# Two one-column GpSimd additions instead of one between two gathers (attention, then a deformable convolution)

## The chip, the cores and the metric

The kernel runs on 1 core of one Trainium2 chip. The metric is the device time of one execution in microseconds (us); the time before is the median of 3 runs. PE is the matmul engine (TensorE), DVE the vector engine, ACT the scalar engine, POOL is GpSimd and SP the engine that issues the other DMAs.

## The reference, cut to what matters

Two layers on four images of 128 channels and 64x64 positions. The first is a group normalisation, an attention with 4 heads over all 4096 positions, a projection and the skip connection. The second is a modulated deformable convolution: a 3x3 convolution gives each position, for 9 taps and 8 groups of channels, two offsets and a mask; each tap then samples `feat_s` between four pixels at its own place, and the samples go through `W_dcn`.

```python
q, k, v = jnp.split(qkv, 3, axis=1)
attn = jax.nn.softmax(jnp.einsum('bhqd,bhkd->bhqk', q, k) * scale, axis=-1)
x = proj(attn @ v) + skip
om = conv2d(conv2d(concat([x, feat_up * 2]), W_off), W_om) + b_om
...
val = gather(y0, x0) * ((1 - ly) * (1 - lx)) + gather(y0, x0 + 1) * ((1 - ly) * lx) \
    + gather(y0 + 1, x0) * (ly * (1 - lx)) + gather(y0 + 1, x0 + 1) * (ly * lx)
out = relu(jnp.einsum('bgckhw,ogck->bohw', val * mask, w) + bias) + x
```

## The kernel before, in words

The work goes in 32 steps (`STEPS`), 8 to an image (a batch `b`), each of 512 queries (8 image rows). A step is a loop over 32 key tiles `kt`: PE makes the scores of a key tile into a small ring of PSUM banks, ACT takes their exponentials, PE weighs the values. Beside this the loop finds the row maxima of the next step's scores (PE, and DVE at L905); the last step of an image has no next step in its image, so it goes without them. The first step of an image finds its own maxima first.

Inside the same loop the deformable convolution of the step before runs in tiles of 128 positions (`SUB` = 4 to a step, so 128 tiles in all; tile number n belongs to step `r` and place `t` with n = 4r + t - 1). One of the nine taps is dense: it is made with matmuls. The other eight taps are picked: 8 taps x 8 groups = 64 gathers to a tile, in 4 parts of 16. A gather (L469) is an indirect DMA that POOL issues: for each of 128 positions it fetches one row of 64 numbers from a table of patches in HBM into `g`.

POOL's whole program is those gathers, in tile order. The part of a tile begins with one addition that carries the waits (`carry_waits`, L440): for part 0 on `idx_ready` (DVE has worked out where the tile's points lie, L1012), and for each part on `val_ready` (DVE is done with the same part of the tile before, so its place in `g` is free). Between two gathers stands an addition of one column of `carrier` (L465), whose result nothing reads but the semaphore `rested`.

DVE takes a part in `sample_part`: it waits for the part's 16 gathers, weighs them (L1035) and sums them (L1036, which frees the place in `g`). PE turns the result (L780), ACT copies it (L574), and after the fourth part PE multiplies by the weights (L768). The order on each engine is the order in which the code is written. A tile's part is sampled at odd `kt`, so in a full step a tile has 8 key tiles of time. After the last step of attention two more rounds of the loop (`STEPS` and `STEPS + 1`) have only the convolution: five tiles, 123 to 127, are gathered and sampled in them.

The constants `RUN` and `RESTS` say how many additions stand where:

```python
for j in range(CUTS[part] * GROUPS, CUTS[part + 1] * GROUPS):
    if j % RUN == 0:
        for r in range(1 if j == CUTS[part] * GROUPS else 0, RESTS):
            col = 2 + j // RUN * RESTS + r
            last = nc.gpsimd.tensor_tensor(carrier[:, col:col + 1], carrier[:, 0:1], carrier[:, 0:1],
                                           ALU.add)
        if j + RUN == PICKED * GROUPS:
            last.then_inc(rested, 1)
    nc.gpsimd.indirect_dma_start(
        out=g[:, j, :], out_offset=None, in_=patches[b],
```

Of the kernel before, what the change touches and what calls it, by code (L numbers as in the profile page):

```python
# [57 lines left out]
OUT_ROWS = (0, 3 * HD, HD, 2 * HD)  # L58
SUM_ROWS = (HD, 2 * HD, 0, 3 * HD)
USES_OM = SUB // 2  # L60
RUN, RESTS = 1, 1
STEP_COLS = SUB + 1
assert USES_KV % 2 == 0 and len(MAX_KT) == DOUBLES and KT_TILE == 2 * PARTS

# [1124 lines left out]
```

How the kernel before makes its waits and increments, by code:

```python
            def wait_free(self, eng, name):  # L310
                for k, slot in enumerate(self.slots(name)):
                    if positive(self.earlier(name, k)):
                        eng.wait_ge(ring_free[slot], self.earlier(name, k))
# [1 line left out]
            def wait_read(self, eng, name, ks=None):  # L315
                for k, slot in enumerate(self.slots(name)):
                    if ks is None or k in ks:
                        eng.wait_ge(ring_free[slot], self.earlier(name, k) + 1)
# [1 line left out]
            def wait_full(self, eng, name):  # L320
                eng.wait_ge(ring_full, self.fulls + (self.at[name][2] + 1))
# [43 lines left out]
            def __call__(self, instruction):  # L365
                instruction.then_inc(self.sem, 1)
                self.n += 1
                self.eng.wait_ge(self.sem, self.first + self.n)
# [19 lines left out]
        @block.sync  # L388
# [4 lines left out]
            def prepare(b):  # L393
                if positive(b):
                    sp.wait_ge(p_used, b * STEPS_B)
                sp.dma_start(xb.rearrange("p (s n) -> p s n", s=STEPS_B),
                             x[bass.ds(b * STEPS_B, STEPS_B), :, :].rearrange("s c n -> c s n")).then_inc(x_loaded, 16)
# [1 line left out]
            def load_query_tile(s):  # L400
                if positive(s):
                    sp.wait_ge(q_ready, s)
                sp.dma_start(xq[:, :], x[bass.ds(s, 1), :, :].rearrange("s c n -> c (s n)")).then_inc(xq_loaded, 16)
# [25 lines left out]
            walk(sp, prepare, step)
            sp.wait_ge(out_stored, 16 * STEPS)
```

## Time and profile before

| what | us or count |
|---|---|
| median of 3 runs | 15721.53 (15705.81 to 15764.61) |
| the profiled execution's own time | 15857.27 |
| its span, first to last instruction | 15855.5 |
| POOL busy | 9956.8 (63% of the span) |
| PE busy | 8445.2 (53%) |
| DVE busy | 6419.9 (40%) |
| ACT busy | 3585.3 (23%) |
| mean granted clock of PE | 0.735 of full speed |

The profiled execution is 0.9% longer than the median of the runs without a profile. Each engine's share is a mean over steps that have different limits, so no share by itself names the bound; the rows further down are for that.

### The profile page before, as it was taken

What the parts mean: (1) busy time and instruction counts of PE and PEld (TensorE: products, weight loads), DVE (VectorE), ACT (ScalarE), POOL (GpSimd) and SP (SyncE); (2) the same over time, 40 slices, a digit from 0 to 9 for tenths busy, and PEclk for the clock granted to TensorE, in tenths of its full rate; (3) what the DMA queues carried; (4) which work ended last, traced back from release to release, by engine and by line L of the source; (5) the groups of instructions that cost most, each with busy time, mean ns of one, the idle gap of its engine ahead of it and who ended that gap; (6) DMA issues with size and microseconds to landing.
All of it is one profiled execution on the core that took longest, in us unless ns stands there. A gap on an engine that the chain in (4) does not pass through costs nothing. (4 is left out here: it accounts for less than half of the span.)

```text
span 15855.5 us, 143096 instructions
## 1 busy us (share of the span) xinstructions
PE 8445.2 (53%) x47860; PEld 3982.9 (25%) x47860; DVE 6419.9 (40%) x9011; ACT 3585.3 (23%) x4568; POOL 9956.8 (63%) x16389
## 2 busy tenths in 40 slices
PE   5555555554655555555455555555455554555632
PEld 1222222222222222222122222222122222222222
DVE  4344444434444344443444434444244444444432
ACT  2222222221222222222122222222212222222211
POOL 0366667674666666667366766666746666666678
PEclk7777777776777777776677777777667777777765
DMA  1222101010010000001001100000101100000011
GB/s 52 64 59 56 46 20 23 20 22 20 21 29 20 21 19 22 21 20 29 12 21 26 23 19 21 20 21 20 27 13 23 24 21 21 21 20 21 21 22 24
DMA packets 406340, 404.90 MB, mean 26 GB/s; under 512 B 145824, under 2 KB 236320, under 8 KB 405536
## 3 DMA queue, kind: packets, MB, share of 16 engines
q0 software_dynamic: 262144, 268.96, 8.0%
q10 hardware_dynamic: 97920, 71.35, 1.4%
q1 hardware_dynamic: 45472, 54.53, 1.3%
q8 instruction: 424, 6.95, 0.2%
q14 instruction: 380, 3.11, 0.1%
HBM read 350.22 MB, written 44.04 MB: 25 GB/s over the span
## 5 line engine op out<-in xcount | busy, mean ns | idle before, releaser
L469 POOL DMA_INDIRECT g<-patches,idx x8192 | 7957.8, 971 | 1356.1 <-issue 1266.3
L905 DVE TENSOR_REDUCE mx<-ring 128x2 f32<-128x1024 f32 x2048 | 2412.7, 1220 | 6238.1 <-remote 3701.3
L721 PE MATMUL ring<-qf,kf 32*128 32x512 f32 x8192 | 1632.6, 875 | 3641.2 <-DVE mx L905 1519.5
L541 ACT ACTIVATE p<-ring 128x1024 f32<-128x1024 f32 x2048 | 1984.7, 1021 | 6483.6 <-PE ring L724 3430.6
L440 POOL TENSOR_TENSOR carrier<-carrier 128x1 f32<-128x1 f32 x512 | 104.4, 204 | 4373.6 <-DVE idx L1012 2383.3
L465 POOL TENSOR_TENSOR carrier<-carrier 128x1 f32<-128x1 f32 x7680 | 1894.3, 247 | 154.9 <-issue 5.1
L734 PE MATMUL ps_a<-p,v 128*64 128x512 f32 x4096 | 1544.1, 840 | 37.1 <-DVE shared L932 29.7
L721 PEld LDWEIGHTS ring<-qf,kf 32*128 32x128 f32 x8192 | 430.2, 239 | 4047.8 <-issue 2547.8
L666 PE MATMUL ring<-k_high,q_high 32*128 32x512 bf16 x4096 | 466.3, 443 | 1838.7 <-ACT p L541 767.0
L708 PE MATMUL ps_x<-fx,hats 128*128 128x208 f32 x6144 | 1340.4, 372 | 95.1 <-DVE dval L1068 44.4
L734 PE MATMUL ps_b<-p,v 128*64 128x512 f32 x4096 | 1276.6, 704 | 11.6 <-issue 11.4
L708 PEld LDWEIGHTS ps_x<-fx,hats 128*128 128x128 f32 x6144 | 1170.1, 208 | 403.5 <-issue 326.6
L1036 DVE TENSOR_REDUCE val<-g 128x256 f32<-128x1024 f32 x512 | 959.3, 1874 | 17.6
L1048 DVE TENSOR_TENSOR hats<-hats 128x1536 f32<-128x1536 f32 x256 | 449.5, 1756 | 1065.9 <-ACT hats L560 821.5
L574 ACT COPY vt<-ps_x 128x256 f32<-128x256 f32 (+1 forms) x512 | 203.8, 398 | 2919.5 <-remote 1608.8
L690 PE MATMUL ring<-ident_s,dpos 128*128 128x128 f32 x2048 | 409.1, 365 | 831.5 <-DVE mx L905 455.3
L666 PEld LDWEIGHTS ring<-k_high,q_high 32*128 32x128 bf16 x4096 | 116.3, 93 | 2763.3 <-issue 1909.8
L1035 DVE TENSOR_TENSOR g<-g,weights 128x1024 f32<-128x1024 f32 x512 | 628.7, 1228 | 356.5 <-DMA g<-patches,idx 330.1
L1067 DVE TENSOR_TENSOR ps_x<-ps_x,chosen 128x416 f32<-128x416 f32 x512 | 305.8, 597 | 922.2 <-remote 681.4
L734 PEld LDWEIGHTS ps_b<-p,v 128*64 128x64 f32 x4096 | 374.5, 176 | 918.4 <-issue 918.4
L690 PEld LDWEIGHTS ring<-ident_s,dpos 128*128 128x128 f32 x2048 | 329.9, 188 | 925.4 <-DVE mx L905 491.3
L560 ACT ACTIVATE hats<-hats,ones_s 128x1024 f32<-128x1024 f32 x512 | 559.4, 1147 | 0.4
(125 smaller groups left out, 7265.0 us busy)
## 6 DMA issues: line engine op xcount, KB each, us to landing
g<-patches,idx POOLq DMA_INDIRECT x8192
patch_in<-in_fpad ACTq DMA_DIRECT2D x544, 64.0 KB
patches<-patch_out ACTq DMA_DIRECT2D x136, 256.0 KB
fx<-in_fpad SPq DMA_DIRECT2D x20, 416.0 KB
p<-in_x SPq DMA_DIRECT2D x4, 2048.0 KB
xq<-in_x SPq DMA_DIRECT2D x32, 256.0 KB
fs_s<-in_fs SPq DMA_DIRECT2D x32, 256.0 KB
xs<-in_x SPq DMA_DIRECT2D x32, 256.0 KB
```

Of the source, the lines that this page charges most:

```text
L465: last = nc.gpsimd.tensor_tensor(carrier[:, col:col + 1], carrier[:, 0:1], carrier[:, 0:1], ALU.add)
L469: nc.gpsimd.indirect_dma_start(out=g[:, j, :], out_offset=None, in_=patches[b], in_offset=bass.IndirectOffsetOnAxis(ap=idx[:, t, j:j + 1], ...
L541: nc.scalar.activation(p[:, (2 * kt + pair) % 4, :, :], ring[slot][:, :, :], ACT.Exp, scale=SCALE)\
L560: last = nc.scalar.activation(part, part, ACT.Relu, bias=ones_s[:, 0:1], scale=-1.0)
L666: last = mm(ring[slots[h // 2]][:, h % 2, :], q_part[rows, sub * 128:(sub + 1) * 128], k_part[rows, c * 512:(c + 1) * 512], start=n == 0, ...
L690: last = tr(ring[slot][:, axis, j * 128:(j + 1) * 128], dpos[:, t, 1 - axis, at:at + 1].to_broadcast([128, 128]), ident_s[:, :])
L708: last = mm(cells, hats[:, i % 2, 1 + pair, j * 128:(j + 1) * 128], fx[:, pair, :, group * GC:(group + 1) * GC], start=pair == 0, stop=pai ...
L721: mm(ring[slots[h // 2]][:, h % 2, :], kf[rows, n], qf[rows, :], start=True, stop=False)
L734: last = mm(ps_of[h][row:row + 2 * HD, :], v_bytes[:, col:col + 2 * HD], p[:, (2 * kt + h // 2) % 4, h % 2, :], start=kt == 0, stop=kt == ...
L905: V.tensor_reduce(mx[:, n:n + 2, c], ring[slot][:, :, :], AX.X, ALU.max).then_inc(ring_free[slot], 1)
L1035: then(V.tensor_tensor(patch, patch, w4.unsqueeze(2).to_broadcast([128, (j1 - j0) * 4, GC]), ALU.mult))
L1036: V.tensor_reduce(val[:, 0:(j1 - j0) * GC].rearrange("p (j c) -> p j c", c=GC), picked.rearrange("p j (k c) -> p j c k", c=GC), AX.X, ALU. ...
```

## The change

`RESTS` goes from 1 to 2, so two one-column additions stand between two gathers where one stood. In front of the first gather of a part, where only the addition with the waits stood, there is now one more behind it. Every one of the 8192 gathers thus has one addition more ahead of it. Each addition writes its own column of `carrier`, which grows with it.

```diff
-RUN, RESTS = 1, 1
+RUN, RESTS = 1, 2
```

PE, DVE and ACT have the same rows in the same order. POOL's order at the start of its program is this (first tile, part 0; `patches0` is the table of image 0, and the words in brackets are the semaphores that an instruction waits for). Before:

```order
L440 TENSOR_TENSOR carrier<-carrier 128x1 [waits idx_ready1,patch_stored,carrier_set]
L469 DMA g<-patches0,idx 128x64
L465 TENSOR_TENSOR carrier<-carrier 128x1
L469 DMA g<-patches0,idx 128x64
L465 TENSOR_TENSOR carrier<-carrier 128x1
```

and now:

```order
L440 TENSOR_TENSOR carrier<-carrier 128x1 [waits idx_ready1,patch_stored,carrier_set]
L465 TENSOR_TENSOR carrier<-carrier 128x1
L469 DMA g<-patches0,idx 128x64
L465 TENSOR_TENSOR carrier<-carrier 128x1 x2
L469 DMA g<-patches0,idx 128x64
L465 TENSOR_TENSOR carrier<-carrier 128x1 x2
```

Nothing was moved past anything else: the addition with the waits still opens the part, one addition stands behind it, and each later gather has two ahead of it.

At the other end of the program, where the last tile (127) goes from its third to its fourth part, POOL had

```order
L469 DMA g<-patches3,idx 128x64
L440 TENSOR_TENSOR carrier<-carrier 128x1 [waits carried,val_ready]
L469 DMA g<-patches3,idx 128x64
L465 TENSOR_TENSOR carrier<-carrier 128x1
L469 DMA g<-patches3,idx 128x64
```

and has now

```order
L469 DMA g<-patches3,idx 128x64
L440 TENSOR_TENSOR carrier<-carrier 128x1 [waits carried,val_ready]
L465 TENSOR_TENSOR carrier<-carrier 128x1
L469 DMA g<-patches3,idx 128x64
L465 TENSOR_TENSOR carrier<-carrier 128x1 x2
L469 DMA g<-patches3,idx 128x64
```

The waits are the same and stand at the same instruction.

## Rows read from the trace of the kernel before

**Rows 1.** The page: busy time, share of the span and instructions of each engine.

```profile
PE 8445.2 (53%) x47860; PEld 3982.9 (25%) x47860; DVE 6419.9 (40%) x9011; ACT 3585.3 (23%) x4568; POOL 9956.8 (63%) x16389
```

**Rows 2.** Waits, whole run: in total us, times, longest us.

```profile
POOL carrier L440 <- DVE idx L1012: 2383.3, 32, 538.0
POOL carrier L440 <- DVE val L1036: 1977.9, 190, 60.0
...
DVE g L1035 <- DMA g<-patches,idx: 330.1, 26, 17.8
```

**Rows 3.** Groups by line: busy us, mean ns | idle before, releaser.

```profile
L469 POOL DMA_INDIRECT g<-patches,idx x8192 | 7957.8, 971 | 1356.1 <-issue 1266.3
...
L465 POOL TENSOR_TENSOR carrier<-carrier 128x1 f32<-128x1 f32 x7680 | 1894.3, 247 | 154.9 <-issue 5.1
```

**Rows 4.** POOL in time, step 16: start us, us, instruction, idle before.

```profile
8026.94 0.21 POOL L465 TENSOR_TENSOR carrier<-carrier 128x1 f32<-128x1 f32 x1
8027.31 0.96 POOL L469 DMA_INDIRECT g<-patches,idx  x1 [0.15 <-issue]
8028.29 0.20 POOL L465 TENSOR_TENSOR carrier<-carrier 128x1 f32<-128x1 f32 x1
...
8038.90 0.19 POOL L440 TENSOR_TENSOR carrier<-carrier 128x1 f32<-128x1 f32 x1 [9.31 <-DVE val L1036]
8039.54 0.96 POOL L469 DMA_INDIRECT g<-patches,idx  x1 [0.45 <-issue]
...
8069.14 1.44 POOL L465 TENSOR_TENSOR carrier<-carrier 128x1 f32<-128x1 f32 x1
8070.73 0.96 POOL L469 DMA_INDIRECT g<-patches,idx  x1
...
8084.07 0.96 POOL L469 DMA_INDIRECT g<-patches,idx  x1 [0.15 <-issue]
```

**Rows 5.** DVE in time, steps 16 and 17; the second row takes the part gathered until 8085.0.

```profile
8068.79 1.75 DVE L1048 TENSOR_TENSOR hats<-hats 128x1536 f32<-128x1536 f32 x1
...
8159.77 1.23 DVE L1035 TENSOR_TENSOR g<-g,weights 128x1024 f32<-128x1024 f32 x1
```

**Rows 6.** Windows: length, busy us of PE, PEld, DVE, ACT, POOL; clock; DMA.

```profile
8622.00:9086.00 464.00, 255.15 (x1492) 121.30 (x1488) 197.56 (x278) 110.32 (x139) 311.87 (x517) 0.75 0.10 21
...
15385.00:15842.00 457.00, 117.97 (x486) 100.47 (x485) 132.39 (x215) 56.45 (x87) 401.48 (x639) 0.60 0.11 24
```

**Rows 7.** Line L1035 after 15385 us: its runs, and its waits (us, times).

```profile
L1035 DVE TENSOR_TENSOR g<-g,weights x21: 1224/1225/1297, 15396.9 to 15843.6; 128x1024 f32<-128x1024 f32 x21
...
  DMA g<-patches,idx: 265.3, 20
```

**Rows 8.** POOL in time: start of tile 123, and the last gather.

```profile
15383.64 1.16 POOL L440 TENSOR_TENSOR carrier<-carrier 128x1 f32<-128x1 f32 x1 [8.23 <-DVE idx L1012]
...
15840.99 0.95 POOL L469 DMA_INDIRECT g<-patches,idx  x1 [0.15 <-issue]
```

**Rows 9.** DVE in time, last steps of images 0, 2 and 3.

```profile
3409.51 1.23 DVE L1035 TENSOR_TENSOR g<-g,weights 128x1024 f32<-128x1024 f32 x1 [12.81 <-DMA g<-patches,idx]
...
11085.19 1.22 DVE L1035 TENSOR_TENSOR g<-g,weights 128x1024 f32<-128x1024 f32 x1
...
15074.65 1.23 DVE L1035 TENSOR_TENSOR g<-g,weights 128x1024 f32<-128x1024 f32 x1
```

**Rows 10.** POOL in time, the same three places.

```profile
3291.85 0.20 POOL L440 TENSOR_TENSOR carrier<-carrier 128x1 f32<-128x1 f32 x1 [36.57 <-DVE idx L1012]
...
11079.72 0.95 POOL L469 DMA_INDIRECT g<-patches,idx  x1 [0.15 <-issue]
...
15071.28 0.96 POOL L469 DMA_INDIRECT g<-patches,idx  x1 [0.15 <-POOL carrier L465]
```

**Rows 11.** POOL in time, two instructions in a row at the program's start.

```profile
0.25 0.10 POOL L1180 MEMSET const-float32-0.0<- 128x1 f32 x1 [0.25 <-issue]
0.28 0.10 POOL L1180 MEMSET const-float32-1.0<- 128x1 f32 x1
```

**Rows 12.** Line L1035, whole run: duration ns min/median/max, first and last start.

```profile
L1035 DVE TENSOR_TENSOR g<-g,weights x512: 1224/1225/1298, 684.6 to 15843.6; 128x1024 f32<-128x1024 f32 x171
```

## The prediction

> **What bounds the kernel now.** I began with the busy shares [rows 1]: no engine is over 63%, so most of the run is a chain that goes from engine to engine, and the question is only whether POOL's gathers are a link of it. The view of waits answers that from both sides [rows 2]. POOL waits for DVE in two ways: 2383.3 us for a tile's points (538.0 of it once, at the start) and 1977.9 us for a place in `g`. DVE waits for gathers only 26 times, 330.1 us in all. So over most of the run POOL is early and stands still, and a slower POOL costs nothing there; everything hangs on where those 26 waits are.
>
> A steady step shows how early. In step 16 the 16 gathers of one part end at 8084.07 + 0.96 = 8085.0 [rows 4], and DVE takes that part at 8159.8, in step 17 [rows 5], 75 us later. Step 18 lasts 464 us with POOL busy 311.9 [rows 6]. I listed all 512 parts this way: in the full steps the time in hand is some 65 to 100 us.
>
> The waits lie in two kinds of places. **The tail:** when attention has ended, tiles 123 to 127 are left. POOL starts them at 15383.6, when DVE has the points, and issues their 320 gathers up to 15841.0 + 0.95 without another wait for DVE [rows 8]; POOL is busy 401.5 of 457 us [rows 6], and DVE stands waiting for gathers before 20 of its 21 parts there, 265.3 us [rows 7]. In this stretch POOL alone sets the pace: 457 / 320 = 1.43 us to a gather. **The last step of an image:** it has no maxima to find, so its key tiles pass faster, while POOL has as many gathers as ever. In image 0 DVE waits for four parts in it, the last at 3409.5 [rows 9]; in image 3 it is near.
>
> **The cost of one more addition.** The change adds 8192 additions, one per gather, and takes nothing away. In the stream now an addition starts 0.01 to 0.02 us after the gather ahead of it ends and lasts 0.20; then 0.15 us pass, and the gather lasts 0.96 [rows 4]. The trace has no addition right behind another, so the price s of the second is bounded. Below: two fills of POOL start 0.03 us apart, though each lasts 0.10 [rows 11], so instructions without inputs can overlap; s is at least 0.03. Above: from an addition's start to the next start 8027.31 - 8026.94 = 0.37 us pass, so s is at most 0.37, if the 0.15 us behind an addition were paid twice. I take s = 0.20 + 0.01 = 0.21, the addition itself and the hand-over, because the nearest rows are those of the same instruction, and because the engine seems not to run ahead past an addition: when one is held up for 1.44 us (8069.14 to 8070.58), the gather behind it starts 0.15 us after its end as always, at 8070.73 [rows 4].
>
> The mean addition is longer, 0.247 us [rows 3], since some are held up. The one at 8069.14 ends when DVE's L1048 does, at 8068.79 + 1.75 = 8070.54 [rows 5]. One DVE instruction holds up one place in POOL's stream, whether one or two additions stand there, so I don't count that twice.
>
> The Trainium skill ("Perfetto Trace Analysis", GPSIMD Engine Instruction) says not to believe the span of a GpSimd instruction and to time such instructions by the spacing of their starts. By that spacing s would be the upper bound, and the sum that of rival 2.
>
> **The sum, place by place.**
> - Full steps: 8192 x 0.21 = 1720 us more of POOL's time in all, out of 2383 + 1978 us of waiting. A part comes 16 x 0.21 = 3.4 us later, against 65 us in hand. Nothing on the path: 0. What hides it is DVE's, PE's and ACT's own step; without that cover it would cost 4 x 64 x 0.21 = 54 us a step.
> - The tail: 320 x 0.21 = 67.2 us, all of it on the path. Its start hangs on DVE's points and doesn't move.
> - Image 0, last step: POOL runs without a wait from 3291.9 [rows 10] through five parts, and DVE has waited for the last of them at 3409.5 [rows 9]: 80 x 0.21 = 16.8 us. Here PE and ACT wait for DVE in their turn (DVE's sum goes to PE's L780 at the next key tile), so I take the delay as kept to the end.
> - Image 1: more time in hand than in image 2: 0. Image 2: the gathers of the first part end at 11079.72 + 0.95 = 11080.7 [rows 10], DVE comes at 11085.2 [rows 9], 4.5 us later. It needs 15843.6 - 15841.9 = 1.7 for the landing [rows 7, 8], so 2.8 are free: 16 x 0.21 - 2.8 = 0.6 us.
> - Image 3, last step: four parts in a row, 64 x 0.21 = 13.4; the last ends at 15072.2 [rows 10] and is taken at 15074.7 [rows 9], 2.5 - 1.7 = 0.8 free: 12.6 us.
>
> Sum: 67.2 + 16.8 + 0.6 + 12.6 = 97 us. The profiled execution's 15857.3 would become 15954; the median of the runs is 136 us lower, and since POOL's pace in the tail has no reason to differ there, I add the 97 us to the median: 15819, 0.6% slower. About 0.5% (79 us) is what a measurement of this kernel can tell from no change, and the sum passes it at s = 0.17 (464 gathers on the path: 464 x 0.17 = 79). At s = 0.03 the sum is 14 us, and at 0.37 it is 118 + 30 + 3 + 23 = 174.
>
> **Rivals.**
> 1. The second addition overlaps with the first, s from 0.03 to 0.15. For it: the fills that overlap [rows 11]. Against: fills read nothing, and the held-up addition held up its gather in full [rows 4]. It gives 14 to 68 us, 15736 to 15790: not slower by what can be told. The point that decides is s = 0.17. Chance 0.31.
> 2. The second addition costs the whole spacing, s from 0.28 to 0.37: the start of the next instruction, not the end of the last, is what an addition really holds back. It gives 130 to 174 us, 15850 to 15895. For it: each addition has those 0.15 us behind it. Against: they come between an addition and a gather, and a second addition has no gather behind it. Chance 0.12.
> 3. The additions hold DVE up in the full steps. Bound: L1035 is the widest instruction with two inputs, and its 512 runs last 1224 to 1298 ns [rows 12], though many meet a POOL addition; a wait of 0.07 us before each would be 36 us. Even that on top of the forecast gives 15855. The Trainium skill ("SBUF — State Buffer", two separate sides) says that GpSimd and a DVE instruction with two inputs in SBUF lock each other out for a whole instruction, whoever starts first. By that rule the trace agrees for POOL (the addition held until 8070.5) and shows little the other way. Chance 0.03.
> 4. Faster: with more space between them the gathers get shorter. The pair on the path would have to lose 0.17 us net, so a gather 0.38 of its 0.96. Against: a gather after 9.31 us of standing still also lasts 0.96 [rows 4], so there is nothing that a pause relaxes. It would give 15640. Chance 0.03.
>
> **How the numbers follow.** The forecast (s from 0.15 to 0.27) has a chance of 0.51 and, as its own range, 15790 to 15845. Of it some four fifths lie above 0.5%. So slower 0.41 + 0.12 + 0.03 = 0.56, the same 0.10 + 0.31 = 0.41, faster 0.03. The range for 8 times in 10 leaves out the faster rival, the lower end of the first and the top of the second, and takes in that the runs of before differ by 59 us among themselves: 15750 to 15895.
>
> **What would show it.** In the changed kernel's profile: L465 with 15872 additions; in the full steps the same step length, no wait of L1035, and POOL's waits for `val` and `idx` shorter by some 1600 us together; additions 0.21 us apart from start to start; the tail from the start of tile 123 to the last gather at 524 us instead of 457; L1035's waits for gathers at 400 to 430 us instead of 330. It is wrong if the two additions start much closer together or further apart than 0.21, if the last steps of the images take the delay back (29 us of the 97 hang on that), or if the full steps change their length, for which I see no reason.

## The result

The changed kernel took 13902.28 us (median of 8 runs, 13883.23 to 13908.43), the kernel before 15757.86 us beside it (8 runs, 15690.31 to 15807.93): a ratio of 0.8826, 95% interval 0.8808 to 0.8844. It is 11.7% faster. The forecast was 15819 us, and 0.6% slower; the prediction was wrong, in sign and in size.

### The profile page after: what moved, and what is told of

It reads as the page before. It is cut to its first block and busy times, and to the rows that moved or that the text cites. A ratio compares the mean times of both kernels' runs of the same rounds, so it can differ in the third digit from the quotient of the medians.

```text
span 13893.6 us, 151288 instructions
## 1 busy us (share of the span) xinstructions
PE 8384.1 (60%) x47860; PEld 3839.8 (28%) x47860; DVE 6433.1 (46%) x9011; ACT 3588.9 (26%) x4568; POOL 11520.6 (83%) x24581
## 5 line engine op out<-in xcount | busy, mean ns | idle before, releaser
L465 POOL TENSOR_TENSOR carrier<-carrier 128x1 f32<-128x1 f32 x15872 | 3513.2, 251 | 142.9
L905 DVE TENSOR_REDUCE mx<-ring 128x2 f32<-128x1024 f32 x2048 | 2410.6, 1219 | 2328.0 <-PE ring L666 1673.4
L541 ACT ACTIVATE p<-ring 128x1024 f32<-128x1024 f32 x2048 | 1984.7, 1021 | 4888.5 <-PE ring L724 3903.0
L1035 DVE TENSOR_TENSOR g<-g,weights 128x1024 f32<-128x1024 f32 x512 | 631.5, 1233 | 4168.0 <-DMA g<-patches,idx 4161.3
L780 PE MATMUL ps_x<-ident_s,val 128*128 128x128 f32 x1024 | 296.1, 384 | 2439.8 <-DVE val L1036 2276.1
L708 PE MATMUL ps_x<-fx,hats 128*128 128x208 f32 x6144 | 1254.3, 355 | 23.3 <-DVE dval L1068 13.7
L708 PEld LDWEIGHTS ps_x<-fx,hats 128*128 128x128 f32 x6144 | 1092.1, 195 | 304.8 <-issue 280.1
L574 ACT COPY vt<-ps_x 128x256 f32<-128x256 f32 (+1 forms) x512 | 203.9, 398 | 3554.4 <-PE ps_x L780 1604.2
L440 POOL TENSOR_TENSOR carrier<-carrier 128x1 f32<-128x1 f32 x512 | 107.3, 210 | 969.2 <-DVE idx L1012 959.8
L780 PEld LDWEIGHTS ps_x<-ident_s,val 128*128 128x128 f32 x1024 | 135.0, 178 | 2656.4 <-DVE val L1036 2448.0
L666 PE MATMUL ring<-k_high,q_high 32*128 32x512 bf16 x4096 | 457.8, 435 | 607.4 <-DVE mx L905 489.4
L724 PE MATMUL ring<-mq,ones_b 32*128 32x512 bf16 x4096 | 562.9, 513 | 0.0
L734 PEld LDWEIGHTS ps_a<-p,v 128*64 128x64 f32 x4096 | 263.3, 177 | 1022.5 <-issue 956.3
L666 PEld LDWEIGHTS ring<-k_high,q_high 32*128 32x128 bf16 x4096 | 114.6, 93 | 1543.0 <-issue 965.7
```

The costliest lines, as they stand in the source:

```text
L541: nc.scalar.activation(p[:, (2 * kt + pair) % 4, :, :], ring[slot][:, :, :], ACT.Exp, scale=SCALE)\
L666: last = mm(ring[slots[h // 2]][:, h % 2, :], q_part[rows, sub * 128:(sub + 1) * 128], k_part[rows, c * 512:(c + 1) * 512], start=n == 0, ...
L708: last = mm(cells, hats[:, i % 2, 1 + pair, j * 128:(j + 1) * 128], fx[:, pair, :, group * GC:(group + 1) * GC], start=pair == 0, stop=pai ...
L724: last = mm(ring[slots[h // 2]][:, h % 2, :], ones_b[rows, :], mq[rows, :], start=False, stop=True)
L734: last = mm(ps_of[h][row:row + 2 * HD, :], v_bytes[:, col:col + 2 * HD], p[:, (2 * kt + h // 2) % 4, h % 2, :], start=kt == 0, stop=kt == ...
L905: V.tensor_reduce(mx[:, n:n + 2, c], ring[slot][:, :, :], AX.X, ALU.max).then_inc(ring_free[slot], 1)
```

## The profile after

The page's line of busy times, which answers to [rows 1]:

```profile
PE 8384.1 (60%) x47860; PEld 3839.8 (28%) x47860; DVE 6433.1 (46%) x9011; ACT 3588.9 (26%) x4568; POOL 11520.6 (83%) x24581
```

PE, DVE and ACT did the same instructions in nearly the same busy time (PE 8445.2 before, DVE 6419.9, ACT 3585.3). POOL is busy 1563.8 us longer. So nearly all of the 1962 us of span (15855.5 to 13893.6) went out of waits. The groups by line, as in [rows 3], and L1035's (busy us, mean ns | idle before):

```profile
L469 POOL DMA_INDIRECT g<-patches,idx x8192 | 7930.1, 968 | 1247.0 <-issue 1079.0
L465 POOL TENSOR_TENSOR carrier<-carrier 128x1 f32<-128x1 f32 x15872 | 3513.2, 251 | 142.9
L1035 DVE TENSOR_TENSOR g<-g,weights 128x1024 f32<-128x1024 f32 x512 | 631.5, 1233 | 4168.0 <-DMA g<-patches,idx 4161.3
```

The change was made (15872 additions), and a gather lasts 968 ns where it lasted 971. POOL in time, as in [rows 4] (start us, us, instruction; two additions that overlap are one row):

```profile
8002.24 0.34 POOL L465 TENSOR_TENSOR carrier<-carrier 128x1 f32<-128x1 f32 x2
8002.73 0.96 POOL L469 DMA_INDIRECT g<-patches,idx  x1 [0.15 <-issue]
8003.70 0.35 POOL L465 TENSOR_TENSOR carrier<-carrier 128x1 f32<-128x1 f32 x2
8004.20 0.96 POOL L469 DMA_INDIRECT g<-patches,idx  x1 [0.15 <-issue]
```

Over the whole trace the second addition starts 0.144 us after the first (0.34 less the 0.20 of one). From one gather's start to the next's the median goes from 1.333 to 1.471 us.

The waits of the changed kernel, whole run, as in [rows 2] (us in total, times, longest):

```profile
DVE g L1035 <- DMA g<-patches,idx: 4161.3, 472, 20.2
...
DVE mx L905 <- PE ring L666: 1673.4, 426, 9.9
...
PEld ring L721 <- issue: 1098.9, 606, 8.5
...
POOL carrier L440 <- DVE idx L1012: 959.8, 4, 541.8
```

POOL now waits only at the start and at the three changes of image, and DVE waits before 472 of the 512 parts: POOL's stream sets the pace of the run. Windows of one full step and of the tail, as in [rows 6]:

```profile
7877.00:8283.00 406.00, 258.32 (x1487) 117.59 (x1485) 197.93 (x279) 108.48 (x137) 362.26 (x770) 0.78 0.11 24
...
13378.00:13881.00 503.00, 121.76 (x459) 103.73 (x459) 127.79 (x208) 51.70 (x80) 447.40 (x966) 0.57 0.10 22
```

In the window of a full step PE is busy 255 us before [rows 6] and 258 after, at mean granted clocks of 0.75 and 0.78, so the clock is not where the time went.

Two things stand here together. A step with POOL as its limit lasts 404 us, which is *shorter* than the 470 us in which POOL was not the limit. And the tail, where POOL was the limit already, got longer. The whole difference of 1962 us, by the starts of L929 (a reciprocal on DVE, once a step) in both traces:

| stretch | before | after | difference |
|---|---|---|---|
| 23 full steps, mean | 471.2 | 403.6 | -1553 together |
| step 1 | 424 | 308 | -116 |
| first steps of images 1 to 3 | 639, 657, 627 | 547, 549, 549 | -276 |
| last steps of images 0 to 3 | 381, 439, 465, 423 | 395 each | -129 |
| step 0 | 447 | 451 | +3 |
| from the last L929 to the end | 517 | 626 | +109 |

## What the full steps were waiting for

The waits of the kernel *before* have rows that the prediction passed over:

```profile
DVE mx L905 <- remote: 3701.3, 306, 51.7
...
PEld ring L721 <- issue: 2547.8, 664, 49.8
ACT p L541 <- remote: 2509.4, 189, 48.1
...
ACT vt L574 <- remote: 1608.8, 174, 40.2
```

"Remote" says that the semaphore rose and let the instruction go, but that no instruction that raises it had ended in the 1.5 us ahead. On one core that is odd. All three wait for PE. In the changed kernel the only row of this kind is one wait of 1.1 us. One such wait in time, DVE, ACT and PE of the kernel before:

```profile
5305.61 0.27 PE L783 MATMUL ps_x<-ident_s,dval 128*128 128x128 f32 x1
5306.90 2.35 DVE L905 TENSOR_REDUCE mx<-ring 128x2 f32<-128x1024 f32 x2 [9.75 <-remote]
5309.31 0.11 PEld L666 LDWEIGHTS ring<-k_high,q_high 32*128 32x128 bf16 x4 [3.67 <-DVE mx L905]
...
5310.14 0.64 PE L666 MATMUL ring<-k_high,q_low 32*128 32x512 bf16 x4
...
5320.34 0.48 ACT L574 COPY vt<-ps_x 128x384 f32<-128x384 f32 x1 [20.07 <-issue]
...
5346.24 2.36 DVE L905 TENSOR_REDUCE mx<-ring 128x2 f32<-128x1024 f32 x2 [25.45 <-remote]
...
5348.66 2.09 PE L721 MATMUL ring<-qf,kf 32*128 32x512 f32 x8 [37.87 <-issue]
```

PE ended L783 at 5305.9 and went on; ACT, which waits for it, starts its copy at 5320.3, 14.5 us late. PE ended its scores at 5310.8; DVE starts on them at 5346.2, 35.5 us later, having stood still for the last 25. The other direction is prompt: L905 ends at 5346.24 + 2.36 = 5348.60 and PE starts at 5348.66. POOL had issued gathers since 5263.6, and just ahead of DVE's start it does this:

```profile
5344.45 0.96 POOL L469 DMA_INDIRECT g<-patches,idx  x1 [0.15 <-issue]
5345.42 0.21 POOL L465 TENSOR_TENSOR carrier<-carrier 128x1 f32<-128x1 f32 x1
5346.44 0.95 POOL L469 DMA_INDIRECT g<-patches,idx  x1 [0.81 <-issue]
```

In that stream the waits for PE ended 0.04 us after PE until 5271, then 1.5, 1.2, 0.1, 1.3, 2.9, 7.6, 5.1, 5.5, 14.5 and 25.5 us late, and the last ended in that pause of 0.81 us. Not all end so: of the 447 waits over 5 us late in this trace, 135 (30%) end at most 1.5 us behind a space of over 0.5 us between two gathers, where at random times inside them it would be 9%.

To count this I took six pairs in which DVE or ACT waits for PE (L905 for L666, L541 for L724, L574 for L780 or L783, L1067 for L708, L549 for L690, L568 for L768). From the later of PE's end and the consumer's own readiness I measured to the consumer's start, and called over 2 us late. Before: 801 of 2922 waits are late, 6020 us together, the longest 44.5; 796 of them began while POOL was issuing gathers; of the some 700 waits that began while it stood still, 5 are late. After: 3 of 2541, the longest 2.6 us. The Trainium skill ("Perfetto Trace Analysis", Summary: the profiler window per engine type) says that the end of a TensorE instruction in a profile is an estimate and that a signal's way is outside the window. In the changed kernel the same measure gives 0.04 us in the median and under 0.06 in nine waits of ten, so that error is small beside waits of 2 to 44 us.

The trace also records when semaphores rise, though not every rise. Before the change, 903 of the 3477 recorded rises that belong to PE stand more than 2 us behind the last PE instruction that could have made them; after it, 6 of 2875. The 3568 rises by which DVE and ACT hand the ring back to PE stand 0.01 us behind their instruction, 99 of 100 of them by at most 0.011 us. So it is at least PE's signal itself that rises late.

**The theory:** a stream of gathers above some rate makes what PE has finished known late to DVE and ACT; the delay grows as long as the stream lasts. The second addition brings the stream below that rate. **Rivals:** POOL's being busy, or its additions, cause it; what counts is only whether POOL runs ahead of DVE; the bytes or rows of the gathers do it; any transfer does; or the second instruction as such helps.

## Experiments

Diffs stand against the changed kernel; where the text says one addition, `RUN, RESTS = 1, 1` goes with them. e7, e8 and e9 leave out a part of what is sampled and fill `g` with zeros at the start. Runs without a range ran once. Time before is that on the same chip; it differs by 6% from chip to chip, so late waits too are best compared on one chip. Together (period: median us from one gather's start to the next within a part; for the mixed patterns e5 and e11 the mean of 1.471 and 1.333 by their shares. Held-up gathers come later: the mean is 1.40 in the kernel before and 1.58 in the changed one):

| run | period | time | before, same chip | full step | late waits | their sum, longest |
|---|---|---|---|---|---|---|
| e1_none | 1.252 | 17385.73 | 16519.87 | 522 | 785 | 8141, 62.2 |
| e8_half_parts | 1.278 | 16758.07 | 15801.6 | 507 | 843 | 8212, 48 |
| kernel before | 1.333 | 15757.86 | | 470 | 801 | 6020, 44.5 |
| e7_rows | 1.337 | 15665.03 | 15801.6 | 467 | 799 | 5690, 50.9 |
| e4_wide | 1.388 | 14939.31 | 16519.87 | 440 | 711 | 4128, 32.2 |
| e11_half | 1.402 | 14631.94 | 16733.93 | 430 | 714 | 3496, 19.3 |
| e5_three4 | 1.437 | 13638.78 | 15801.6 | 396 | 38 | 97, 4.5 |
| changed kernel | 1.471 | 13902.28 | 15757.86 | 404.5 | 3 | 7, 2.6 |
| e2_three | 1.609 | 14949.01 | 16519.87 | 437 | 3 | 7, 3.0 |

**None, and three.** First no addition between gathers but one at a tile's end (e1_none), then three (e2_three).

```diff
-                        if j % RUN == 0:
-                            for r in range(1 if j == CUTS[part] * GROUPS else 0, RESTS):
...
+                        if j + 1 == PICKED * GROUPS:
+                            last = nc.gpsimd.tensor_tensor(carrier[:, 2:2 + 1], carrier[:, 0:1], carrier[:, 0:1], ALU.add)
```

```diff
-RUN, RESTS = 1, 2
+RUN, RESTS = 1, 3
```

> No addition between the gathers of a part, one at the end of a tile. Theory H (what PE has finished is seen late by DVE and ACT while gathers follow each other closely; the time between one gather's end and the next one's start, 0.375 us before and 0.512 us after, decides): the gathers come closer than before, so the waits for finished PE work grow, and the run is slower than before, over 16000 us. Rival P (what counts is only that POOL no longer runs ahead of DVE, so that it never stands still in between): POOL runs ahead even further, as before, about 15750 us, with waits of the same size.

> Three additions between two gathers. Both theories: POOL sets the pace of the full steps, each gather costs another 0.144 us (the spacing of two additions in the profile after), 8192 x 0.144 = 1180 us more than with two: about 15080 us, with no late PE work. Anything near 13900 would mean that POOL does not set the pace with two.

Waits of the first and of the second:

```profile
DVE mx L901 <- remote: 3994.8, 325, 53.1
ACT p L537 <- remote: 3334.3, 227, 70.4
```

```profile
DVE g L1035 <- DMA g<-patches,idx: 5272.1, 486, 22.3
DVE mx L905 <- PE ring L666: 1825.2, 481, 9.9
```

With none, POOL has less work and runs further ahead (it waits 4205.8 us for `val`, 1977.9 before), and the kernel is 866 us slower than before on that chip; if only running ahead counted, it should have stayed as it was. With three, as with two, 3 waits are late, and DVE only waits longer for POOL. Time has a minimum between one and three: below it late waits set the steps, above it POOL does.

**One wide addition for two narrow ones.** The engine's time, without a second instruction.

```diff
-RUN, RESTS = 1, 2
+RUN, RESTS = 1, 1
...
-                                last = nc.gpsimd.tensor_tensor(carrier[:, col:col + 1], carrier[:, 0:1], carrier[:, 0:1],
+                                last = nc.gpsimd.tensor_tensor(wide_out[:, j, :], wide_in[:, :], wide_in[:, :],
```

> One addition between two gathers as before, but of 32 columns instead of one, so that it lasts longer. Theory H: only the time between gathers counts; if the wide addition brings it from 0.375 towards 0.51 us, the late PE work is gone, and the time is that of POOL's pace or better: 13300 to 14000 us. Rival C (a second instruction between two gathers is what lets the others through): one instruction as before, so about 15700 us.

The 32 columns bought 0.055 us only (a gather every 1.388 us), and the time, 14939.31 us, fits neither side's range. The late waits come to 4128 us, where e1_none had 8141 at 1.252 us on this chip. So more space helps without a second instruction.

**The same additions, elsewhere.** One between gathers, and sixteen more at each part's start: as many as in the changed kernel.

```diff
-RUN, RESTS = 1, 2
+RUN, RESTS = 1, 1
...
+                    for r in range(16):
+                        last = nc.gpsimd.tensor_tensor(carrier[:, 66 + 16 * part + r:67 + 16 * part + r], carrier[:, 0:1], carrier[:, 0:1], ALU.add)
```

> As many additions as after the change, but placed otherwise: one between two gathers as before, and the other 16 of a part in a row at the part's start (about 2.3 us of pause for 16 gathers). Theory H: inside a part the gathers stand 0.375 us apart as before, so PE work is seen late again and more than half of the gain is lost: over 14800 us. Rival P, or a mean rate that counts: the same POOL work per part as after, so within 100 us of 13900.

It took 14408.24 us (16519.87 before on that chip), between what the two sides expected: a pause of 2.35 us every 16 gathers, as this row of POOL in time has it, seems to undo part of a delay that grows again within each part (640 late waits, the longest 12.4 us). The changed kernel wasn't run on this chip, so it isn't shown how far the place of the additions, and how far the chip, makes the difference from 13902.

```profile
8017.39 2.35 POOL L462 TENSOR_TENSOR carrier<-carrier 128x1 f32<-128x1 f32 x16
```

**Half the parts.** Two additions in parts 0 and 1 of each tile, one in parts 2 and 3.

```diff
-                            for r in range(1 if j == CUTS[part] * GROUPS else 0, RESTS):
+                            for r in range(1 if j == CUTS[part] * GROUPS else 0, 2 if part < 2 else 1):
```

> Two additions ahead of the gathers of parts 0 and 1 of a tile, one ahead of those of parts 2 and 3. Theory H: the late waits for PE all fall while POOL issues parts 2 and 3, in the same execution; and as the wait builds up over a run of close gathers (in the trace of before over some 80 us), 42 us of them make shorter waits than before: about 14300 to 14700 us. Rival P (what counts is only whether POOL runs ahead): late waits in all four parts, or in none.

The time, 14957.88 us (15801.6 before on that chip), missed the range that was expected. By the part that POOL was in when the wait began to be late, the late waits are these:

| | part 0 | part 1 | part 2 | part 3 |
|---|---|---|---|---|
| before | 144 | 229 | 206 | 217 |
| e6_halves | 84 | 17 | 209 | 245 |

The expected "all" in parts 2 and 3 is 454 of 555. Within one run the late waits mostly follow the spacing of the moment; those in part 0 would be the delay that parts 2 and 3 left behind, which this run doesn't show by itself.

**Where the limit lies.** Two additions ahead of three gathers of four and one ahead of the fourth (e5_three4), then two and one in turn (e11_half).

```diff
-                            for r in range(1 if j == CUTS[part] * GROUPS else 0, RESTS):
+                            for r in range(1 if j == CUTS[part] * GROUPS else 0, 1 if j % 4 == 3 else 2):
```

```diff
+                            for r in range(1 if j == CUTS[part] * GROUPS else 0, 1 if j % 2 == 1 else 2):
```

> Two additions ahead of three gathers of four, one ahead of the fourth: the mean start-to-start of gathers in a run is 1.437 us, between the wide addition (1.388, 711 late waits for PE over 2 us, 14939 us) and the change (1.471, 3 late waits, 13902 us). Theory H with a limit on the mean rate that lies between 1.39 and 1.44: no late waits, POOL sets the pace, 31 steps get 256 x 0.034 = 9 us shorter: about 13600 us. If the limit lies above 1.44, or if each single close pair holds PE's results up: late waits in the hundreds and over 14000 us.

> Two additions ahead of every other gather, one ahead of the rest: 1.402 us from gather to gather on the mean, between the wide addition (1.388: 711 late waits, 14939 us) and three of four (1.437: 38 late waits, 13639 us). Theory H with a limit on the mean rate of gathers near 1.43 us: late waits in the hundreds, 14000 to 14800 us. If the limit lies under 1.40: no late waits and 13639 - 8192 x 0.035 = 13350 us.

At a mean of 1.437 us there are 38 late waits, at 1.402 714. But that is on another chip, where the last experiment finds hundreds at 1.437 too. On e5's own chip the limit is only shown to lie between 1.337 us (e7_rows, below: 799 late waits) and 1.437.

**Bytes and rows.** Rows of 32 numbers instead of 64 (e7_rows), then 64 positions to a gather instead of 128 (e8_half_parts), both with one addition.

```diff
-                            out=g[:, j, :], out_offset=None, in_=patches[b],
+                            out=g[:, j, 0:PATCH // 2], out_offset=None, in_=patches[b].rearrange("r (h c) -> (r h) c", h=2),
```

```diff
-                            out=g[:, j, :], out_offset=None, in_=patches[b],
-                            in_offset=bass.IndirectOffsetOnAxis(ap=idx[:, t, j:j + 1], axis=0),
+                            out=g[0:64, j, :], out_offset=None, in_=patches[b],
+                            in_offset=bass.IndirectOffsetOnAxis(ap=idx[0:64, t, j:j + 1], axis=0),
```

> The kernel before, with gathers of 32 numbers to a row instead of 64 (half of each patch is left out, and rows are taken at other places), the same number of gathers and of rows. If it is the bytes of the gathers that hold PE's results up: at half the bytes no late waits, under 13900 us. If it is the number of gathers, rows or the time between them: late waits as before, about 15750 us (16500 on the chip of the last runs).

> The kernel before, with gathers for 64 positions instead of 128 (half of the samples are left out): a gather should take some 0.5 us, the space between two stays 0.375 us. If the space itself decides (0.375 late, 0.513 not): late waits while POOL issues, about as many per us of its issuing as before. If the rate of rows decides (before 128/1.333 = 96 per us, wide addition 92, both late; the change 87, not late): 64/0.87 = 74 per us, no late waits, under 13300 us, since POOL needs far less than a step. If it is the rate of gathers or of their completions: 1.15 gathers per us instead of 0.75, late waits longer than before.

Half the bytes change next to nothing: 799 late waits where the kernel before had 801. With half the rows a gather lasts 0.915 us (0.5 was expected), the space between two stays 0.375 us, and the late waits get longer, 8212 us where e7_rows has 5690 on the same chip:

```profile
L469 POOL DMA_INDIRECT g<-patches,idx x8192 | 7497.1, 915 | 1529.7 <-issue 1442.4 <-POOL carrier L465 3.4 <-DVE val L1037 1.1
```

```profile
DVE mx L906 <- remote: 4928.4, 341, 52.3
```

There 64 rows come every 1.278 us, about half of what the kernel before asks for, and the delay is worse. So neither bytes nor rows nor the space alone decide; what is left is the number of gathers in a time.

**POOL busy, without gathers.** One gather to a part; seven additions stand in for each of the other fifteen.

```diff
+                        if j in [CUTS[k] * GROUPS for k in range(PARTS)]:
                             nc.gpsimd.indirect_dma_start(
...
+                        else:
+                            for r in range(7):
+                                col = 66 + 7 * j + r
+                                nc.gpsimd.tensor_tensor(carrier[:, col:col + 1], carrier[:, 0:1], carrier[:, 0:1], ALU.add)
```

> The kernel before with one gather per part; in place of each of the other 15 stand seven more one-column additions (7 x 0.144 = 1.0 us, about a gather's time), so 15 of 16 samples are left out and POOL is as busy as before. If it is the gathers as transfers (their descriptors or completions) that hold PE's results up: no late waits over 2 us, and the full steps show what the other engines need by themselves, 355 to 385 us, under 13000 us. If POOL being busy without a pause is enough: late waits in the hundreds as before, about 15700 us.

Busy times and waits of that run:

```profile
PE 7914.5 (68%) x47860; PEld 3720.0 (32%) x47860; DVE 6428.3 (55%) x9012; ACT 3581.9 (31%) x4568; POOL 10545.5 (90%) x62469
```

```profile
DVE mx L911 <- PE ring L671: 2549.0, 665, 9.9
DVE g L1041 <- DMA g<-patches,idx: 1537.4, 234, 15.3
```

POOL is busy 90% of the span, more than in any other run, and 8 waits are late. It took 11689.77 us (16733.93 before on that chip), and a full step 334 us, shorter than was expected. So POOL's being busy with additions doesn't do it.

**Other transfers.** The changed kernel with 60 small transfers more in each step, from SP's queue.

```diff
+                if attends(s):
+                    for k in range(60):
+                        if positive(s * 60 + k):
+                            sp.wait_ge(small_loaded, (s * 60 + k) * 16)
+                        sp.dma_start(small[:, :], ident[0:16, 0:64]).then_inc(small_loaded, 16)
...
+            sp.wait_ge(small_loaded, STEPS * 60 * 16)
```

> The changed kernel with 60 small transfers more in each step (16 rows of 256 bytes from DRAM, one after the other, issued by SP), which nothing waits for. If the end of any transfer, whatever its queue, adds to what holds TensorE's finished work up: over 100 late waits at the stretches in which these transfers run, and 14000 to 14800 us. If only the gathers that POOL starts do it: no more than 10 late waits and 13850 to 13980 us.

13892.8 us and 3 late waits, as without them. The transfers were there, by the page's list of issues:

```profile
small<-in_ident SPq DMA_DIRECT2D x1920, 4.0 KB
```

They come in a burst of some 100 us in each step, one in 1.6 us; with the gathers, a transfer starts every 0.83 us there, and none of the 583 waits for PE in these bursts is late. So transfers of another queue, of this size (16 rows) and number, don't add to it; denser or larger ones weren't tried.

**The better version, and the chip.** e5's pattern, and one addition only in the last five tiles, where POOL alone sets the pace. It ran twice, the second time beside the changed kernel.

```diff
+                            for r in range(1 if j == CUTS[part] * GROUPS else 0, 1 if tail or j % 4 == 3 else 2):
...
-            gather(B - 1, STEPS, 0)
+            for n in range(STEPS * SUB - SUB, STEPS * SUB + 1):
+                gather(B - 1, n // SUB, n % SUB, True)
```

> Two additions ahead of three gathers of four, one ahead of the fourth, and in the last five tiles (the 320 gathers of the tail, where POOL alone sets the pace) one ahead of each. Theory: in the tail each gather saves 0.104 us of 1.437, 320 x 0.104 = 33 us, so 13639 - 33 = 13605 us, 0.865 of before. If late PE results cost as much in the tail as in the full steps, there is no gain on 13639 or a loss.

> The changed kernel once more, on the chip of the two runs beside it. The theory (a stream of gathers that start more often than one in about 1.44 us makes what TensorE has finished known late to VectorE and ScalarE): a gather starts every 1.47 us, so no more than 10 late waits (over 2 us) and 13850 to 13950 us, whatever the kernel before takes on this chip. If the limit of this chip is above 1.47 us: over 100 late waits and over 14000 us.

> Two additions behind three gathers of four and one behind the fourth, and one addition behind every gather in the last five tiles: a gather every 1.437 us in the mean. On a chip whose limit is below that: some 40 late waits, 13560 to 13620 us, 0.975 to 0.985 of the changed kernel. On a chip whose limit is above it: several hundred late waits of 4 us in the mean, and 13550 to 13650 us all the same, since POOL's stream and not the late waits still sets the full steps (389 us where 532 waits were late).

First: 13567.0 us (13545.75 to 13598.11) against 16733.93, a ratio of 0.8102, 0.8055 to 0.815, with 532 late waits. They are 3.8 us late in the mean, and the full steps are no longer for them (389 us in the median, 396 in the second run), so the number of late waits alone doesn't tell their cost. Second, on another chip: 13598.79 us (13595.28 to 13602.15), 0.8613 of 15806.92 (0.8576 to 0.865), with 37 late waits; the changed kernel there 13897.01 us (13893.98 to 13900.65), with 2. So this version beats both, the changed kernel by 2.1% (13598.79 / 13897.01 = 0.979; the runs don't overlap). The tail, from the last L929 to the end, takes 580 us there where e5_three4 took 612 on another chip, about the 33 us expected. Waits of the first and of the second run:

```profile
DVE mx L906 <- remote: 2374.2, 270, 19.3
```

```profile
DVE g L1036 <- DMA g<-patches,idx: 3682.1, 456, 19.7
```

The limit thus depends on the chip at hand: a period of 1.437 us is above it on two chips and below it on a third, whose kernel before is the slowest too. Whether 1.471 us is enough on that third chip wasn't tried; at 1.609 us (e2_three) the chip whose kernel before took 16519.87 us had 3 late waits.

## Why the prediction was wrong

- **"Full steps ... Nothing on the path: 0"** is the step that failed, and it failed by -1553 us. It took the full steps for DVE's, PE's and ACT's own pace, because POOL had 65 to 100 us in hand there. The time in hand was real, but it proved only that nobody waited for gathers. It didn't prove that the gathers cost nobody anything. The largest row of the view of waits, L905 held by "remote" for 3701.3 us, said that something else held the step up, and wasn't followed. What the runs showed in its place: before the change, 801 waits of DVE and ACT for PE's finished work are late, by 6020 us together, and 796 of them began while POOL was issuing gathers; with the second addition 3 are late, and a full step takes 403.6 us instead of 471.2, which is now POOL's own pace. The first steps of images 1 to 3 and step 1 gained another 392 us, as the table shows; what each of them waited for wasn't followed.
- **The cost of the addition, 0.21 us,** was mis-sized: 0.144 by the spacing of starts. Additions do overlap, as rival 1 had it; with 0.144 the prediction's own sum would have been 464 x 0.144 = 67 us, within 0.5%. The argument from the gather that was held up in full was about another pair of instructions.
- **The tail, 67.2 us.** From the start of tile 123 to the end of the last gather it went from 458.3 to 499.5 us: 41 more, which is the right mechanism with the smaller price. L1035's rows there answer to [rows 7]:

```profile
L1035 DVE TENSOR_TENSOR g<-g,weights x21: 1224/1226/1256, 13382.4 to 13881.8; 128x1024 f32<-128x1024 f32 x21
...
  DMA g<-patches,idx: 335.8, 21
```

  Another 68 us, which no step had, come from POOL's being late now: tile 123 starts 113 us behind the last L929 (13380.8 - 13267.5), not 45.
- **The last steps of the images, 30 us.** Image 0's got longer, 381 to 395; the other three got shorter. All four now last what POOL's stream takes.
- **L1035's waits, 400 to 430 us,** are 4161.3: POOL became the bound of the whole run. POOL's waits for `val` were to shrink, together with those for `idx`, by 1600 us; they went from 4361.2 to 959.8.
- **Rival 3** is out: L1035 lasts 1224 to 1299 ns as in [rows 12]. **Rival 4** had the sign and not the mechanism: a gather lasts what it did, 968 ns for 971. Its case against itself, that a pause relaxes nothing, looked at the gather's own length; what a pause relaxes is in DVE's and ACT's waits. The Trainium skill ("SBUF — State Buffer", Who interferes with whom) says that a DMA never contends with a compute engine. The busy rows agree, DVE 6419.9 and 6433.1; the cost of the gathers stood in no engine's busy time, but in waits.

That the rate of gathers holds PE's finished work up is shown by the runs, and by the recorded rises it is at least the signal that is late. What in the chip it is (whether the data are late too, and what fills up) isn't shown; that it behaves like something which each gather fills a little and which drains at a fixed rate is argued from the growth of the delays alone.

## What to carry to other kernels

Time in hand on an engine shows that others don't wait for its results, not that its stream is free: look first at the largest wait whose releaser the profile can't name, and ask who was streaming while it grew. With many small gathers from POOL, vary the space between them on the chip at hand by a tenth of a microsecond either way before trusting their rate, and take the space with the shortest time. Here nearly all late waits were gone at the best space that was tried on two chips, and not on a third. In stretches where only the gathers set the pace, issue them without it.

## What the runs showed of the hardware

- A dense stream of indirect gathers from POOL makes PE's semaphores rise late, so that DVE and ACT see PE's finished work up to 62.2 us late (e1_none), while the signals by which DVE and ACT free PE's ring stay prompt (0.01 us). On chips whose kernel before takes some 15800 us, one gather in 1.333 or 1.337 us is too dense (799 to 801 late waits) and one in 1.437 us is not (37 and 38). Half the bytes of a gather (799 late waits) or half its rows (843) don't take the delay away.
- The limit differs between chips: the pattern with one gather in 1.437 us has 532 late waits on a third one. So does the kernel before, which goes beyond the limit: 15757.86 us on one and 16733.93 on that third. That the second follows from the first was not tested.
- Two one-column additions of POOL in a row start 0.144 us apart, though each lasts 0.20.
- A gather of 64 positions lasts 915 ns in the mean where one of 128 lasts 971: most of its time isn't in the rows.
